# Moved blocks carried through device memory, and edge tiles staged before they are converted

## The chip, the cores and the metric

One core of one Trainium2 chip runs the whole program in a single launch. The metric is device time in microseconds (us), the median of several runs. The engines are PE (matrix products), DVE, ACT and POOL (elementwise work), and SP, which here does nothing but wait on semaphores and issue DMAs. POOL issues DMAs too, between its own instructions.

## What is computed

Two graph layers over 4096 nodes with 128 features: attention by cosine under an adjacency mask, then a mean over the neighbours with two weight matrices.

```python
def _L0_gnn_ref(x, adj, beta):
    norm2 = jnp.linalg.norm(x, axis=1, keepdims=True)
    cos = beta[0] * (x @ x.T) / (norm2 @ norm2.T + 1e-07)
    masked = cos + (1.0 - adj) * -1000000000.0
    return jax.nn.softmax(masked, axis=1) @ x
def _L1_gnn_ref(h, adj, W_self, W_neigh):
    deg = jnp.clip(jnp.sum(adj, axis=1, keepdims=True), 1.0)
    return h @ W_self + (adj @ h / deg) @ W_neigh
h = jnp.maximum(_layernorm(x, axis=-1), 0.0)
x = x + _L0_gnn_ref(h, adj, L0_gnn_beta)
h = jnp.maximum(_layernorm(x, axis=-1), 0.0)
x = x + _L1_gnn_ref(h, adj, L1_gnn_W_self, L1_gnn_W_neigh)
```

## The kernel before

The scores are symmetric, so each block of scores is computed once and used twice. The rows are cut into 8 row blocks `s` of 512, the columns into 16 column pairs `p` of 256 (two tiles of 128). `PAIR` lists the 72 pairs `(s, p)` in the order in which the main loop takes them, k = 0 to 71; the loop's step k is called iteration k below, on every engine. A row block begins at `FIRST` = 0, 16, 30, 42, 52, 60, 66, 70. For 56 pairs (`FAR`) the block lies off the diagonal and also serves the mirrored rows.

For each pair PE makes two chunks of scores (`score_product`, L1016, three products of 512 columns each) two iterations ahead of their use. ACT takes the exponent of each chunk twice (`exps`, L562 the 16-bit high half, L563 the 32-bit value in place). DVE subtracts (`low_part`, L794), and high and low half together make a "word" of 32 bits. POOL multiplies the words by the edge tile (`mask_near`, L428), and PE multiplies the result into the rows (`attend_near`, L1122 to L1125). For a far pair the words are also turned (transposed): for 43 pairs by PE (`turn`, L1027), then masked by DVE (`mask_far`, L805). PE's `attend_far` (L1097 to L1100) uses either kind.

The other 13 far pairs are "moved": 8, 12, 16, 21, 25, 29, 33, 37, 41, 45, 49, 53, 57. DVE transposes their words in blocks of 32x32 (`transpose_blocks`, L815, in iteration k-1), SP issues 16 DMAs from SBUF to SBUF that put the blocks into place (`move_blocks`, L355), and DVE masks the result (`mask_moved`, L826) some four pairs later, in the iteration before that of the pair that hosts it (`GUEST`; the host is nearly always the next moved pair).

What sets the order. Every engine runs its own written-out program and waits on semaphores. The scores use three PSUM banks in turn (`ring_free`): a score chunk waits until DVE has finished the low half of an earlier chunk. The words lie in two buffers, so ACT's `exps(k)` waits until pair k-2 has been masked, and turned or block-transposed. DVE's order within iteration k before is: low half of chunk 0 of pair k+2, `spill` (L841 or L846), `mask_far(k+1)`, `mask_moved`, `transpose_blocks(k+1)`, low half of chunk 1 of pair k+2; at the first iteration of a row block `new_rows` (L747 to L757) comes ahead of these and needs the rows of x loaded again (`load_x_again`, L345, on SP behind the moves).

Edge tiles come from device memory as 32-bit numbers and are kept as one byte each. Before, POOL issues both kinds as casting DMAs: the near tile (L420) and the mirrored far tile (L446), three iterations ahead.

After the loop (from about 345 us) comes the second layer's own part and then the aggregation over the stored edge tiles (L1142), which PE runs to the end.

Of the kernel before, what the change touches and what calls it, by code (L numbers as in the profile page):

```python
# [5 lines left out]
def gnn_program(nc, x_in, adj_in, beta_in, w_self_in, w_neigh_in, out):  # L6
# [6 lines left out]
    P = 128  # L13
    T = N // P
    ROWS = 512
# [50 lines left out]
    out_v = out.rearrange("(t p) d -> p t d", p=P)  # L66
    inv_row = nc.dram_tensor("inverse_norms", [N], fp32, kind="Internal").ap()

    ctx = ExitStack()
    with ctx:  # L70
# [9 lines left out]
        unit_t = sb("unit_t", [P, 2 * N], fp16)  # L80
        word = sb("word", [P, 2 * TILE], fp32)
# [180 lines left out]

        s_x = [sem(f"x_loaded{i}") for i in range(XP)]
# [3 lines left out]
        s_far_in = [sem(f"far_tile_loaded{i}") for i in range(4)]  # L267
# [24 lines left out]
        s_tab = sem("table_ready")  # L292
        s_scores = sem("score_chunk_ready")
# [5 lines left out]
        s_blocks = sem("blocks_transposed_by_vector")  # L299
        s_moved = sem("blocks_moved")  # L300
# [30 lines left out]
        @block.sync  # L331
        def _(sp):
            sp.dma_start(beta, beta_in.partition_broadcast(P)).then_inc(s_beta, 16)
            for i in range(XP):
                sp.dma_start(x_v3[:, TX * i:TX * (i + 1), 0:D], x_v[:, TX * i:TX * (i + 1), :]).then_inc(s_x[i], 16)

            def load_x_again(s):

                if s == NS - 1:
                    sp.wait_ge(s_pvt, NT - 1)  # L340
                    sp.dma_start(by_tile(x_last), x_v[:, s * TPS:(s + 1) * TPS, :]).then_inc(s_xr_last, 16)
                    return
                if s >= 1:
                    sp.wait_ge(s_evac, 2 * s)
                sp.dma_start(by_tile(x_again[:, :]), x_v[:, s * TPS:(s + 1) * TPS, :]).then_inc(s_xr, 16)  # L345

            def move_blocks(k):

                i = M_BEFORE[k]
                sp.wait_ge(s_blocks, i + 1)  # L350
                if i >= 1:
                    sp.wait_ge(s_far_m, i)
                for a in range(4):
                    for q in range(4):
                        sp.dma_start(slot[32 * a:32 * a + 32, 256 * q:256 * q + 256], packed32[32 * q:32 * q + 32, 256 * a:256 * a + 256]  # L355
                                     ).then_inc(s_moved, 16)

            sp.dma_start(w_in[:, 0:D], w_neigh_in).then_inc(s_w, 16)
            sp.dma_start(w_in[:, D:2 * D], w_self_in).then_inc(s_w, 16)
            for k in range(2, NP):  # L360
                if k in MOVED:
                    move_blocks(k)
                for again in range(NS):
                    if k == min(FIRST[again] + 8, NP - 1):
                        load_x_again(again)

            for g in range(NS - 1):
                sp.wait_ge(s_res, g + 1)
                sp.dma_start(out_v[:, g * TPS:(g + 1) * TPS, :], x_v3[:, g * TPS:(g + 1) * TPS, 0:D]).then_inc(s_out, 16)

            for a, b in ((T - TPS, T - 1), (T - 1, T)):
                sp.wait_ge(s_res, NS - 1 + b - (T - TPS))
                sp.dma_start(out_v[:, a:b, :], x_v3[:, a:b, 0:D]).then_inc(s_out, 16)
            sp.wait_ge(s_out, 16 * (NS + 1))
# [3 lines left out]
        def _(pool):  # L378
# [58 lines left out]
            def load_far(k):  # L437

                m = FAR_BEFORE[k]
                if m == FAR_BEFORE[FIRST[2]]:  # L440

                    pool.wait_ge(s_tab, NS - 1)
                    pool.wait_ge(s_tab_first, 1)
                    pool.wait_ge(s_mean, 1)
                    pool.wait_ge(s_wsplit, 1)
                pool.dma_start(far_adj(k, adj_t), adj_in[k + m + 1].rearrange("p (t c) -> p t c", t=TPS)  # L446
                               ).then_inc(s_far_in[m % 4], 16)
# [14 lines left out]
            load_far(FAR[0])  # L462
# [19 lines left out]
            for k in range(NP):  # L482
# [4 lines left out]
                if k + LEAD < NP:  # L487
                    load_near(k + LEAD)
                    if PAIR[k + LEAD][2]:
                        load_far(k + LEAD)  # L490
# [12 lines left out]
        def _(act):  # L503
# [34 lines left out]
            any_small = act.value_load(small_norm[0:1, :], min_val=0, max_val=1)  # L538

# [44 lines left out]
            def all_exps(general):  # L584

                for k in range(NP):
# [7 lines left out]
                    if k % 2 == 1 and (k + 1) // 2 < NS:  # L594
                        table_high((k + 1) // 2)
                    for s in range(EARLY):
# [37 lines left out]
        def _(dve):  # L634
# [162 lines left out]
            def mask_far(k):  # L797
# [3 lines left out]
                dve.wait_ge(s_far_in[m % 4], 16 * (m // 4 + 1))  # L801
# [8 lines left out]
            def transpose_blocks(k):  # L810

                dve.wait_ge(s_elo, 2 * k + 2)
                if M_BEFORE[k] >= 1:
                    dve.wait_ge(s_moved, 256 * M_BEFORE[k])
# [3 lines left out]
            def mask_moved(k):  # L818

                m, i = FAR_BEFORE[k], M_BEFORE[k]  # L820
                dve.wait_ge(s_moved, 256 * (i + 1))
                dve.wait_ge(s_far_in[m % 4], 16 * (m // 4 + 1))
# [50 lines left out]
            def attention(general):  # L873
# [11 lines left out]
                for k in range(NP):  # L885
# [20 lines left out]
                    if k + 1 in MOVED:  # L906
                        transpose_blocks(k + 1)
                    if k + 2 < NP:
                        low_part(k + 2, 1)
                    if k % 2 == 0 and 3 <= k // 2 + 2 < NS:  # L910
# [65 lines left out]
        def _(pe):  # L976
# [243 lines left out]
            pe.wait_ge(s_evac, 2 * NS)  # L1220
            for g in range(1, NS - 1):
# [79 lines left out]
```

## Time and profile before

| what | us |
|---|---|
| median of 3 runs (490.07 to 492.01) | 490.94 |
| profiled execution, whole | 489.97 |
| its span in the trace | 488.2 |
| PE busy in the span | 456.8 |
| DVE, ACT, POOL busy | 291.9, 262.5, 268.5 |

The profile has one execution: a row of a timeline gives the start in us, the duration, the engine and line, the operation, and in brackets the idle time before it and what ended it. A row of waits gives the total, how often, and the longest. Intervals of neighbouring instructions overlap a little, since an instruction starts before the last has drained, so a cost on an engine is better read from start to start.

### The profile page before, as it was taken

To read this page: it belongs to the slowest core of one execution; us is meant where nothing else is said; L and a number is where in the kernel's file an instruction comes from. 1 tells how busy PE (TensorE), PEld (TensorE's weight loads), DVE (VectorE), ACT (ScalarE), POOL (GpSimd) and SP (SyncE) were. 2 spreads that over 40 slices of the span, in tenths; PEclk is the share of its full clock that TensorE was granted. 3 is DMA by queue.
4 is the path that set the end of the run, shared out by engine and by line. 5 is a ranking of instruction groups with operands and counts; after the bars stand their busy time and mean duration, and the time that the engine had idled before them with its cause. 6 is when DMAs were issued, how large, how long until landed. Compare 5 with 4: busy or idle time off the path is not lost.

```text
span 488.2 us, 12291 instructions
## 1 busy us (share of the span) xinstructions
PE 456.8 (94%) x5096; PEld 378.2 (77%) x5096; DVE 291.9 (60%) x685; ACT 262.5 (54%) x409; POOL 268.5 (55%) x277
## 2 busy tenths in 40 slices
PE   0869998999998999998999989999998999999997
PEld 0748887887787887877878867877797888888886
DVE  5967656767767686767776776686766420122232
ACT  2999686757766567775686658667764000000000
POOL 3999787767975559774697668756562000000000
PEclk9999999999999999999999999999999999999999
DMA  7089888787998777995799869956600000000000
GB/s 183 1 61 66 62 64 101 69 83 76 74 127 84 59 81 67 112 109 51 80 87 88 102 64 89 109 60 50 81 3 2 3 23 21 23 23 23 23 23 21
DMA packets 63036, 30.86 MB, mean 63 GB/s; under 512 B 34560, under 2 KB 62976, under 8 KB 62976
## 3 DMA queue, kind: packets, MB, share of 16 engines
q0 software_dynamic: 39936, 16.79, 48.8%
q1 hardware_dynamic: 23040, 13.25, 9.9%
q8 instruction: 40, 0.66, 0.5%
q14 instruction: 20, 0.16, 0.1%
HBM read 71.43 MB, written 2.10 MB: 151 GB/s over the span
## 4 chain that ended last, share of the span: by engine, by line
PE 70%; DVE 12%; SPq 4%; ACT 4%; POOL 4%; issue 3%; DMA 3%; DVEq 0%; ACTq 0%; POOLq 0%
PE ps L1142 22%; PE ps L1016 13%; PE ps L1027 6%; PE ps L1125 5%; PE ps L1122 5%; PE ps L1124 4%; PE ps L1097 4%; PE ps L1100 4%; PE ps L1099 4%; SPq L355 4%; DVE far L826 2%; DVE word L794 2%; DVE packed L815 2%; ACT word L562 2%; DVE x_sb L757 1%
## 5 line engine op out<-in xcount | busy, mean ns | idle before, releaser
L428 POOL TENSOR_TENSOR near<-word,adj_t 128x1024 f32<-128x1024 f32 x72 | 145.1, 2015 | 87.1 <-DVE word L794 84.3
L562 ACT ACTIVATE word<-ps,small 128x512 f16<-128x512 f32 x144 | 135.6, 942 | 97.4 <-PE ps L1016 76.2
L794 DVE TENSOR_TENSOR word<-ps,word 128x512 f16<-128x512 f32 x144 | 105.7, 734 | 78.6 <-ACT ps L563 78.4
L1016 PE MATMUL ps<-unit_t 128*128 128x512 f16 x432 | 107.7, 379 | 8.7 <-DVE word L794 7.0
L1142 PE MATMUL ps<-table,adj_t 128*128 128x257 f16 x1024 | 114.7, 274 | 0.0
L1142 PEld LDWEIGHTS ps<-table,adj_t 128*128 128x128 fp8e4 x1024 | 100.0, 98 | 13.6
L563 ACT ACTIVATE ps<-ps,small 128x512 f32<-128x512 f32 x144 | 107.5, 746 | 0.0
L1122 PE MATMUL ps<-table,near 128*128 128x129 f16 x576 | 102.6, 219 | 2.5 <-POOL near L428 1.4
L1125 PE MATMUL ps<-table,near 128*128 128x129 f16 x576 | 102.9, 222 | 0.0
L1124 PE MATMUL ps<-table,near 128*128 128x128 f16 x576 | 102.6, 219 | 0.0
L1097 PE MATMUL ps<-table,far 128*128 128x129 f16 x448 | 79.9, 219 | 1.2 <-DVE far L826 0.9
L1100 PE MATMUL ps<-table,far 128*128 128x129 f16 x448 | 80.0, 222 | 0.0
L1099 PE MATMUL ps<-table,far 128*128 128x128 f16 x448 | 79.8, 219 | 0.0
L1016 PEld LDWEIGHTS ps<-unit_t 128*128 128x128 f16 x432 | 38.0, 98 | 47.3 <-DVE word L794 17.8
L1122 PEld LDWEIGHTS ps<-table,near 128*128 128x128 f16 x576 | 57.1, 99 | 5.5 <-DVE x_sb L757 1.7
L805 DVE TENSOR_TENSOR far<-ps,adj_t 128x1024 f32<-128x1024 f32 x43 | 52.6, 1222 | 12.5 <-PE ps L1027 12.2
L1124 PEld LDWEIGHTS ps<-table,near 128*128 128x128 f16 x576 | 55.9, 97 | 1.7
L1125 PEld LDWEIGHTS ps<-table,near 128*128 128x128 f16 x576 | 56.3, 98 | 0.0
L1097 PEld LDWEIGHTS ps<-table,far 128*128 128x128 f16 x448 | 44.3, 99 | 10.8 <-DVE far L805 4.0
L1099 PEld LDWEIGHTS ps<-table,far 128*128 128x128 f16 x448 | 43.6, 97 | 3.8
L1027 PE MATMUL ps<-ident,word 128*128 128x128 f32 x344 | 44.7, 273 | 0.0
L1100 PEld LDWEIGHTS ps<-table,far 128*128 128x128 f16 x448 | 43.8, 98 | 0.0
(87 smaller groups left out, 449.4 us busy)
## 6 DMA issues: line engine op xcount, KB each, us to landing
adj_t<-in_adj_dram POOLq DMA_DIRECT2D x128, 128.0 KB, 4.7
moved_words<-packed SPq DMA_DIRECT2D x208, 32.0 KB, 3.5
x_sb<-in_x_dram SPq DMA_DIRECT2D x4, 512.0 KB, 6.6
x_again<-in_x_dram SPq DMA_DIRECT2D x7, 256.0 KB, 4.3
out_dram<-x_sb SPq DMA_DIRECT2D x7, 256.0 KB, 2.3
far<-in_x_dram SPq DMA_DIRECT2D x1, 256.0 KB, 5.1
out_dram<-x_sb SPq DMA_DIRECT2D x1, 192.0 KB, 2.0
adj_t<-in_L_gnn_W_neigh_dram SPq DMA_DIRECT2D x1, 64.0 KB, 5.3
```

Of the source, the lines that this page charges most:

```text
L428: pool.tensor_tensor(ring(near, k), ring(word, k), adj_t[:, near_adj(k)], ALU.mult).then_inc(s_near, 1)
L562: act.activation(half(word16, k, c, 0, HIGH, TPS), score(k, c), ACT.Exp, bias=exp_bias, scale=exp_scale)
L563: act.activation(score(k, c), score(k, c), ACT.Exp, bias=exp_bias, scale=exp_scale).then_inc(s_exp, 1)
L794: dve.tensor_tensor(half(word16, k, c, 0, LOW, TPS), score(k, c), half(word16, k, c, 0, HIGH, TPS), ALU.subtract).then_inc(s_elo, 1)
L1016: ins = pe.matmul(score(k, c), j, rows, start=i == 0, stop=i == 2)
L1097: pe.matmul(far_acc(c), high, tab(rows, D, TW), start=c == 0 and t == 0, stop=False, skip_group_check=True)
L1099: pe.matmul(far_acc(c, 0, D), high, tab(rows, 0, D), start=False, stop=False, skip_group_check=True)
L1100: last = pe.matmul(far_acc(c), low, tab(rows, D, TW), start=False, stop=t == TPS - 1, skip_group_check=True)
L1122: pe.matmul(acc(s, t), high, tab(rows, D, TW), start=first and c == 0 and t % 2 == 0, stop=False, skip_group_check=True)
L1124: pe.matmul(acc(s, t, 0, D), high, tab(rows, 0, D), start=False, stop=False, skip_group_check=True)
L1125: last = pe.matmul(acc(s, t), low, tab(rows, D, TW), start=False, stop=end and c == 1, skip_group_check=True)
L1142: return pe.matmul(ps[:, agg_bank(g, t), 0:TW], adj_t[:, at:at + P], tab(b), start=(b == 0), stop=(b == T - 1))
```

## The change

The moved words. `transpose_blocks` stands one iteration earlier, behind the second low half of its own pair. The 16 DMAs between two SBUF tensors are replaced by one store of the whole block into a tensor in device memory, `turned_blocks`, which has two halves used in turn, and four fetches from it. DVE's next block transpose waits for the store instead of for the moves. On SP the store of pair k stands at k+3 of its loop and the fetches at k+4.

The mirrored edge tiles. Each is loaded as it is, 32 bits wide, by SP into one of two places of a new buffer `stage` (a far tile with an even number into the first, with an odd one into the second), and converted from there into its bytes: the even ones by POOL (`convert_far`, after the masking of pair k-2 and the issue of a near tile), the odd ones by ACT (`convert`, after the exponents of pair k-1). SP's next load into the same place waits for that conversion. `mask_far` and `mask_moved` wait for the conversion instead of the DMA.

```diff
+    bounce = nc.dram_tensor("turned_blocks", [2, 4, P, ROWS // 2], fp32, kind="Internal").ap()
+        stage = sb("stage", [P, 2 * TILE], fp32)
+        def far_sem(m):
+            return s_adjt_a if m % 2 else s_adjt_p
-            def move_blocks(k):
-                i = M_BEFORE[k]
-                sp.wait_ge(s_blocks, i + 1)
-                if i >= 1:
-                    sp.wait_ge(s_far_m, i)
+            def load_far(k):
+                m = FAR_BEFORE[k]
+                sp.dma_start(stage[:, m % 2 * TILE:(m % 2 + 1) * TILE], adj_in[k + m + 1]).then_inc(s_far_in[m % 2], 16)
+            def store_blocks(k):
+                sp.wait_ge(s_blocks, M_BEFORE[k] + 1)
+                sp.dma_start(bounce[M_BEFORE[k] % 2].rearrange("a p x -> p a x"), packed32[:, :].rearrange("p (a x) -> p a x", a=4)).then_inc(s_stored, 16)
+            def fetch_blocks(k):
+                sp.wait_ge(s_stored, 16 * (M_BEFORE[k] + 1))
+                if M_BEFORE[k] >= 1:
+                    sp.wait_ge(s_far_m, M_BEFORE[k])
                 for a in range(4):
-                    for q in range(4):
-                        sp.dma_start(slot[32 * a:32 * a + 32, 256 * q:256 * q + 256], packed32[32 * q:32 * q + 32, 256 * a:256 * a + 256]
-                                     ).then_inc(s_moved, 16)
+                    sp.dma_start(slot[32 * a:32 * a + 32, :].rearrange("s (q x) -> s q x", q=4), bounce[M_BEFORE[k] % 2, a].rearrange("(q s) x -> s q x", q=4)
+                                 ).then_inc(s_moved, 16)
+            load_far(FAR[0])
+            load_far(FAR[1])
             for k in range(2, NP):
-                if k in MOVED:
-                    move_blocks(k)
+                m = FAR_BEFORE[k]
+                if PAIR[k][2] and m >= 2:
+                    sp.wait_ge(far_sem(m), m // 2)
+                    load_far(k)
+                if k - 3 in MOVED:
+                    store_blocks(k - 3)
+                if k - 4 in MOVED:
+                    fetch_blocks(k - 4)
...
-            def load_far(k):
+            def convert_far(k):
                 m = FAR_BEFORE[k]
+                pool.wait_ge(s_far_in[0], (m // 2 + 1) * 16)
-                pool.dma_start(far_adj(k, adj_t), adj_in[k + m + 1].rearrange("p (t c) -> p t c", t=TPS)
-                               ).then_inc(s_far_in[m % 4], 16)
+                pool.tensor_scalar(far_adj(k, adj_tb), stage[:, 0:TILE].rearrange("p (t c) -> p t c", t=TPS),
+                                   FP8_ONE, 0.0, ALU.mult, ALU.add).then_inc(s_adjt_p, 1)
-            load_far(FAR[0])
...
-                    if PAIR[k + LEAD][2]:
-                        load_far(k + LEAD)
+                if k + 2 < NP and PAIR[k + 2][2] and FAR_BEFORE[k + 2] % 2 == 0:
+                    convert_far(k + 2)
...
+            def convert(k):
+                m = FAR_BEFORE[k]
+                act.wait_ge(s_far_in[1], (m // 2 + 1) * 16)
+                act.activation(far_adj(k, adj_tb), stage[:, TILE:2 * TILE].rearrange("p (t c) -> p t c", t=TPS),
+                               ACT.Copy, scale=float(FP8_ONE)).then_inc(s_adjt_a, 1)
...
+                    if k + 1 < NP and PAIR[k + 1][2] and FAR_BEFORE[k + 1] % 2 == 1:
+                        convert(k + 1)
...
-                    dve.wait_ge(s_moved, 256 * M_BEFORE[k])
+                    dve.wait_ge(s_stored, 16 * M_BEFORE[k])
...
-                    if k + 1 in MOVED:
-                        transpose_blocks(k + 1)
                     if k + 2 < NP:
                         low_part(k + 2, 1)
+                    if k + 2 in MOVED:
+                        transpose_blocks(k + 2)
...
-    nc = _bacc.Bacc("TRN2", target_bir_lowering=False, num_devices=1, dynamic_dma_scratch_size=8192)
+    nc = _bacc.Bacc("TRN2", target_bir_lowering=False, num_devices=1, dynamic_dma_scratch_size=2048)
```

The last line gives up part of the memory that holds POOL's DMA descriptors, to make room for `stage`.

On DVE, in iterations 23 and 24, around the moved pairs 21 and 25. Before, the block transpose of pair 25 (L815) stands between the masking of pair 21 (L826) and the low half of pair 26's second chunk (L794):

```order
L846 TENSOR_TENSOR x_sb<-ps,x_sb 128x2x129 [waits far_pair_attended]
L805 TENSOR_TENSOR far<-ps,adj_t 128x1024 [waits far_pair_attended,far_tile_loaded0,words_transposed]
L794 TENSOR_TENSOR word<-ps,word 128x512 [waits exp_chunk_ready] x2
L846 TENSOR_TENSOR x_sb<-ps,x_sb 128x2x129 [waits far_pair_attended]
L826 TENSOR_TENSOR far<-moved_words,adj_t 128x1024 [waits far_pair_attended,far_tile_loaded1,blocks_moved]
L815 STREAM_TRANSPOSE packed<-word 128x1024 [waits blocks_moved,word_chunk_ready]
L794 TENSOR_TENSOR word<-ps,word 128x512 [waits exp_chunk_ready]
L861 TENSOR_TENSOR unit_t<-ps,unit_t 128x512 [waits h2_high_ready]
```

Now the same stretch (L855 is the transpose, L866 the masking, L834 the low half):

```order
L886 TENSOR_TENSOR x_sb<-ps,x_sb 128x2x129 [waits far_pair_attended]
L845 TENSOR_TENSOR far<-ps,adj_t 128x1024 [waits far_pair_attended,far_adj_by_gpsimd,words_transposed]
L834 TENSOR_TENSOR word<-ps,word 128x512 [waits exp_chunk_ready]
L855 STREAM_TRANSPOSE packed<-word 128x1024 [waits blocks_stored,word_chunk_ready]
L834 TENSOR_TENSOR word<-ps,word 128x512 [waits exp_chunk_ready]
L886 TENSOR_TENSOR x_sb<-ps,x_sb 128x2x129 [waits far_pair_attended]
L866 TENSOR_TENSOR far<-moved_words,adj_t 128x1024 [waits far_pair_attended,far_adj_by_scalar,blocks_moved]
L834 TENSOR_TENSOR word<-ps,word 128x512 [waits exp_chunk_ready]
L901 TENSOR_TENSOR unit_t<-ps,unit_t 128x512 [waits h2_high_ready]
```

The transpose went up over the masking, the spill and one low half, and the second low half now follows the masking at once.

On POOL, at the loop's start, around the masking of near pairs 0 and 1. Before (L446 issues the far tile):

```order
L446 DMA adj_t<-in_adj_dram 128x4x256
L411 TENSOR_SCALAR adj_t<-adj_t 128x16 [waits norm2_ready]
L416 TENSOR_TENSOR adj_t<-adj_t,small 128x8 [waits norm2_scaled]
L416 TENSOR_TENSOR adj_t<-adj_t,small 128x8
L428 TENSOR_TENSOR near<-word,adj_t 128x1024 [waits near_tile_loaded0,word_chunk_ready]
L420 DMA adj_t<-in_adj_dram 128x1024
L446 DMA adj_t<-in_adj_dram 128x4x256
L428 TENSOR_TENSOR near<-word,adj_t 128x1024 [waits near_tile_loaded1,word_chunk_ready]
```

Now (L472 converts a far tile from the stage, L453 masks):

```order
L436 TENSOR_SCALAR adj_t<-adj_t 128x16 [waits norm2_ready]
L441 TENSOR_TENSOR adj_t<-adj_t,small 128x8 [waits norm2_scaled]
L441 TENSOR_TENSOR adj_t<-adj_t,small 128x8
L453 TENSOR_TENSOR near<-word,adj_t 128x1024 [waits near_tile_loaded0,word_chunk_ready]
L445 DMA adj_t<-in_adj_dram 128x1024
L472 TENSOR_SCALAR adj_t<-stage 128x4x256 [waits far_tile_loaded0]
L453 TENSOR_TENSOR near<-word,adj_t 128x1024 [waits near_tile_loaded1,word_chunk_ready]
```

One far issue ahead of the first masking is gone, and a conversion stands where the second was.

On ACT, at iterations 2 and 3. Before:

```order
L562 ACTIVATE word<-ps,small 128x512 [waits score_chunk_ready]
L563 ACTIVATE ps<-ps,small 128x512
L562 ACTIVATE word<-ps,small 128x512 [waits score_chunk_ready,near_words_masked]
L563 ACTIVATE ps<-ps,small 128x512
L529 ACTIVATE table<-adj_t 128x4x128
```

Now (L600 and L601 are the exponents, L575 the conversion); the rows up to the conversion belong to pair 2:

```order
L600 ACTIVATE word<-ps,small 128x512 [waits score_chunk_ready]
L601 ACTIVATE ps<-ps,small 128x512
L575 ACTIVATE adj_t<-stage 128x4x256 [waits far_tile_loaded1]
L600 ACTIVATE word<-ps,small 128x512 [waits score_chunk_ready,near_words_masked]
L601 ACTIVATE ps<-ps,small 128x512
L554 ACTIVATE table<-adj_t 128x4x128
```

A conversion, with a wait for its load, stands between the exponents of pair 2 and those of pair 3.

## Rows read from the trace of the kernel before

**Rows 1.** The page: the chain that ended last, by line
```profile
PE ps L1142 22%; PE ps L1016 13%; PE ps L1027 6%; PE ps L1125 5%; PE ps L1122 5%; PE ps L1124 4%; PE ps L1097 4%; PE ps L1100 4%; PE ps L1099 4%; SPq L355 4%; DVE far L826 2%; DVE word L794 2%; DVE packed L815 2%; ACT word L562 2%; DVE x_sb L757 1%
```

**Rows 2.** PE's waits, whole span: total us, times, longest us
```profile
PE ps L1016 <- DVE word L794: 7.0, 7, 1.6
PE ps L1122 <- POOL near L428: 1.4, 2, 0.9
PE ps L1122 <- DVE x_sb L757: 1.0, 1, 1.0
PE ps L1097 <- DVE far L826: 0.9, 3, 0.5
```

**Rows 3.** PE's waits in 73-76, 148-152, 281-286, 209-213, 319-322 us
```profile
PE ps L1016 <- DVE word L794: 1.3, 1, 1.3
PE ps L1016 <- DVE word L794: 1.4, 1, 1.4
PE ps L1016 <- DVE word L794: 1.6, 1, 1.6
PE ps L1051 <- DVE word L794: 0.4, 1, 0.4
PE ps L1016 <- DVE word L794: 0.3, 1, 0.3
```

**Rows 4.** DVE's timeline, 145 to 152 us
```profile
147.62 1.22 DVE L826 TENSOR_TENSOR far<-moved_words,adj_t 128x1024 f32<-128x1024 f32 x1
148.76 1.24 DVE L815 STREAM_TRANSPOSE packed<-word 128x1024 f32<-128x1024 f32 x1
149.92 0.69 DVE L794 TENSOR_TENSOR word<-ps,word 128x512 f16<-128x512 f32 x1
```

**Rows 5.** DVE's timeline, 107 to 114 us
```profile
108.61 1.24 DVE L815 STREAM_TRANSPOSE packed<-word 128x1024 f32<-128x1024 f32 x1
111.58 1.13 DVE L757 SCALAR_TENSOR_TENSOR x_sb<-ps,small,x_again 128x128 f32<-128x128 f32 x4
```

**Rows 6.** Waits of ACT and of DVE, whole span
```profile
ACT word L562 <- PE ps L1016: 76.2, 50, 3.2
ACT word L562 <- DVE packed L815: 19.9, 10, 2.7
DVE word L794 <- ACT ps L563: 78.4, 74, 2.3
```

**Rows 7.** ACT's timeline, 200 to 212 us, and SP's, 300 to 320 us
```profile
206.66 0.93 ACT L562 ACTIVATE word<-ps,small 128x512 f16<-128x512 f32 x1 [2.47 <-DVE packed L815]
301.83 10.55 SPq L355 DMA_DIRECT2D moved_words<-packed  x16
```

**Rows 8.** The loop, 28 to 345 us: length, busy time of each engine
```profile
28.00:345.00 317.00, 305.15 (x3710) 247.00 (x3710) 222.62 (x370) 223.57 (x329) 233.88 (x225) 1.00 0.83 79
```

**Rows 9.** POOL's timeline, 18 to 82 us
```profile
30.49 2.00 POOL L428 TENSOR_TENSOR near<-word,adj_t 128x1024 f32<-128x1024 f32 x1
32.44 0.63 POOL L420 DMA_DIRECT2D adj_t<-in_adj_dram  x1
33.07 0.76 POOL L446 DMA_DIRECT2D adj_t<-in_adj_dram  x1
33.85 2.02 POOL L428 TENSOR_TENSOR near<-word,adj_t 128x1024 f32<-128x1024 f32 x1
```

**Rows 10.** ACT's timeline, 18 to 82 us: a copy of half the size
```profile
24.59 0.62 ACT L529 ACTIVATE table<-adj_t 128x512 f16<-128x512 f32 x1
45.32 0.93 ACT L562 ACTIVATE word<-ps,small 128x512 f16<-128x512 f32 x1 [0.33 <-PE ps L1016]
```

**Rows 11.** DVE's timeline, 124 to 130 us, and POOL's, 124 to 128 us
```profile
125.21 2.31 DVE L826 TENSOR_TENSOR far<-moved_words,adj_t 128x1024 f32<-128x1024 f32 x1
124.43 2.01 POOL L428 TENSOR_TENSOR near<-word,adj_t 128x1024 f32<-128x1024 f32 x1
```

**Rows 12.** DMA issues: KB each, median us from issue to landing
```profile
x_sb<-in_x_dram SPq DMA_DIRECT2D x4, 512.0 KB, 6.6
```

More of the change, by code:

```diff
@@ L266, in gnn_program @@
         s_near_in = [sem(f"near_tile_loaded{i}") for i in range(4)]
-        s_far_in = [sem(f"far_tile_loaded{i}") for i in range(4)]
+        s_far_in = [sem(f"far_tile_loaded{i}") for i in range(2)]
         s_xr = sem("x_loaded_again")
@@ L292, in gnn_program @@
         s_tab = sem("table_ready")
+        s_adjt_p = sem("far_adj_by_gpsimd")
+        s_adjt_a = sem("far_adj_by_scalar")
         s_scores = sem("score_chunk_ready")
@@ L299, in gnn_program @@
         s_blocks = sem("blocks_transposed_by_vector")
+        s_stored = sem("blocks_stored")
         s_moved = sem("blocks_moved")
@@ L538, in _ @@
             any_small = act.value_load(small_norm[0:1, :], min_val=0, max_val=1)
+            def convert(k):
+                m = FAR_BEFORE[k]
+                act.wait_ge(s_far_in[1], (m // 2 + 1) * 16)
+                if m == FAR_BEFORE[FIRST[2]] + 1:
+                    act.wait_ge(s_tab, NS - 1)
+                    act.wait_ge(s_tab_first, 1)
+                    act.wait_ge(s_mean, 1)
+                    act.wait_ge(s_wsplit, 1)
+                act.activation(far_adj(k, adj_tb), stage[:, TILE:2 * TILE].rearrange("p (t c) -> p t c", t=TPS),
+                               ACT.Copy, scale=float(FP8_ONE)).then_inc(s_adjt_a, 1)
             def load_inverse_norms(k):
@@ L800, in mask_far @@
                 dve.wait_ge(s_turn, n + 1)
-                dve.wait_ge(s_far_in[m % 4], 16 * (m // 4 + 1))
+                dve.wait_ge(far_sem(m), m // 2 + 1)
                 at = ORDER.index(k)
@@ L820, in mask_moved @@
                 m, i = FAR_BEFORE[k], M_BEFORE[k]
-                dve.wait_ge(s_moved, 256 * (i + 1))
-                dve.wait_ge(s_far_in[m % 4], 16 * (m // 4 + 1))
+                dve.wait_ge(s_moved, 64 * (i + 1))
+                dve.wait_ge(far_sem(m), m // 2 + 1)
                 at = ORDER.index(k)
@@ L1220, in _ @@
             pe.wait_ge(s_evac, 2 * NS)
+            pe.wait_ge(s_adjt_p, NT // 2)
+            pe.wait_ge(s_adjt_a, NT // 2)
             for g in range(1, NS - 1):
```

## The prediction

> **What bounds the kernel now.** I read the table of busy times first: PE is busy 456.8 of 488.2 us, and none of its work changes. So the change can win only time in which PE stands still, and not all of that: what lies before 25 us and behind 345 us is not touched. The view to read next is therefore PE's own waits [rows 2]. The reader is to see how little is there: some 7 us for low halves of words (L794), 1.4 for near tiles at the start, 1.0 for rows evacuated, 0.9 for moved words. The chain of waits says otherwise at first sight: SP's move DMAs (L355) hold 4% of it, some 19 us [rows 1]. That is no prize. The chain goes back through whatever released the last step, and while it runs along SP, PE has other work queued.
>
> Third, the same waits by stretch [rows 3]: 1.3 us at 73, 1.4 at 148 (and the same row once more at 225), 1.6 at 281, 0.4 at 209, 0.3 at 319. Fourth, what DVE does at such a place [rows 4]: it masks moved words, then transposes the next moved pair's blocks, and only then makes the low half for which PE waits. From start to start the transpose takes 148.76 to 149.92, 1.16 us.
>
> **The change part by part.**
>
> *The transpose moved up.* Thirteen transposes of 1.16 us leave the place ahead of a low half. PE feels it where it was waiting:
> - At 111 us the evacuation of row block 0 (L757, at 111.58) stands behind a transpose (108.61) [rows 5], and PE waits 1.0 us for it [rows 2]. All goes: 1.0.
> - At 148 and 225 PE waits 1.4 each, of which the transpose is 1.16: 2.3 together; a quarter of a microsecond each stays, since the masking is still ahead.
> - At 281 the transpose of pair 53 now falls in iteration 51, just ahead of row block 3's evacuation, which delays the same low half. Between 0 and 1.16; I take half, 0.6.
> - At 73 nothing: that low half waits for words turned by PE. The 1.3 stays, as do the 0.9 for L826, where the masking itself follows the exponents of a short iteration.
>
> Its new place must be hidden. Behind the second low half DVE next waits for ACT's exponents: 74 such waits of 78.4 us in all, 1.06 each [rows 6], so a transpose of 1.16 mostly fits. Nothing else is queued there except at 281, counted above. ACT gains too: it waited 10 times, 19.9 us, for a transpose before it could refill a word buffer [rows 6]; these waits shorten or go.
>
> *One store and four fetches.* At 206.66 ACT had waited 2.47 us for a transpose that had itself waited behind late moves [rows 7], and PE lost 0.4 at 209; that goes. SP needed 10.55 us for 16 issues [rows 7], 0.66 each; five issues are 3.3. At 301.83 the rows of x for an evacuation were queued behind the 16, and PE lost 0.3 at 319; they now stand far ahead: 0.3. The new path has two landings in a row instead of one. The nearest row for half a megabyte is 6.6 us (four loads at once) [rows 12]; 6.6 for the store, 6.6 for the fetches and 3.3 of issues make 16.5, against five iterations of 317/72 = 4.4 us [rows 8] from the transpose to the masking, 22. I cost it at nothing; were a landing 3 us longer, the masking would begin to wait.
>
> Gains: 1.0 + 2.3 + 0.6 + 0.4 + 0.3 = **4.6 us** (4.0 to 5.2).
>
> *POOL.* It loses 56 issues of 0.76 and gets 28 conversions of 128x1024. No row shows one. It reads one stream where L428 reads two in 2.0 us [rows 9]: between 1.0, half of it, and 2.0; I take the middle, 1.5, as the output is a byte, which no row of POOL writes. Then 42 us are exchanged for 42, in an engine with 83 us idle in the loop [rows 8]. Only at the start is POOL on the path: near tile 1 is masked at 33.85, behind a far issue of 0.76 [rows 9], and PE waits for it (1.4 in two waits, rows 2). A conversion there instead costs 0.2 to 1.2, taken 0.7; the far issue dropped ahead of near tile 0 gives back up to 0.76, taken 0.3. Net **0.4 lost** (-0.5 to 1.2).
>
> The Trainium skill, GPSIMD Engine Reference, section "4.1 Engine selection", calls GpSimd roughly line-rate on one-input operations; with one element per cycle at its 1.2 GHz I estimate 0.9 us and a small fixed part, by which the start would lose nothing. No run here shows it yet.
>
> *ACT.* It gets 28 conversions. A copy of half the size takes 0.62 [rows 10], so one lies between 0.62 and 1.24; I take 1.05, nearer the upper end as the size doubles. That is 29 us into 317 - 224 = 93 us of idle [rows 8]. Behind each conversion the next pair's exponents are queued, then DVE's low half, then PE. In the steady loop ACT waits 50 times, 76.2 us, for scores, 1.5 each [rows 6], so it fits. The exception is the start: ACT has no idle time until 45.32 [rows 10], and the conversion ahead of pair 3's exponents goes through: 0 to 1.05, taken 0.3 since PE is then late by POOL anyway. For the loop another 0.3 (0 to 3). **0.6 lost.**
>
> *A conversion beside a masking.* At 125.21 the masking of moved words took 2.31 us instead of 1.22 [rows 4, 11]: POOL's L428 ran from 124.43 to 126.44 and held it up. At 147.62 POOL issued a DMA and masked nothing, and there it took 1.22. Conversions come where issues were, so up to 13 maskings could lose 1.1. By the order of POOL's work a conversion stands beside only two of them (hosts 12 and 53), where the transpose has just gone away: 0, bounds 0 to 3.
>
> The Trainium skill, SBUF — State Buffer, section "Who interferes with whom", says why: a DVE instruction with two SBUF inputs and a GpSimd instruction that reads SBUF exclude each other for the whole instruction, while descriptor writing is not in that rule. Rows 11 agree. It speaks against this half of the change.
>
> *The smaller descriptor memory* I cost at nothing: SP takes 56 of POOL's 128 loads away.
>
> Sum: -4.6 + 0.4 + 0.6 = -3.6. The profiled execution took 489.97 (488.2 and 1.8 around it), so 486.4; its time lies 1.0 below the median, which becomes 490.94 - 3.6 = **487.3 us**.
>
> **The rivals.**
>
> *More comes free.* ACT's 19.9 us of waits end, everything behind ACT runs earlier, and the waits that I left also go. All PE waits in the loop are the five of rows 3, the second 1.4, the 1.0 and the 0.9: 8.3. Less a start that costs nothing: 482.6. Against it: what remains stands behind PE's own turns and scores.
>
> *Nothing moves.* The released time is lost again: the transpose now delays the next low half wherever ACT is early, the start loses 1.2 + 1.0, ACT's conversions lose 2 more. -4.6 + 4.2: 490.5.
>
> *Slower: POOL becomes the bound.* If a conversion on POOL, with its change from 32 bits to a byte, is far from line rate: POOL is busy 233.9 in the loop, 41 of it far issues, leaving 193 [rows 8, 9]. It fills the 317 us at (317 - 193)/28 = 4.4 us per conversion. At 5 us it needs 333: 16 more, 507. For it: no row of this size; against: its two-input row takes 2.0. ACT's new wait for its load is a smaller case of the same sign: a stage is refilled only behind its last conversion, two far pairs earlier (8.8 us), and landing must stay below that less 2; 6.6 just does [rows 12]. Were it 8, ACT would wait about 1 us at 28 places, a third of them on PE's path: 487.3 + 9 = 496.
>
> **How the numbers follow.** Forecast 0.48, more comes free 0.12, nothing moves 0.30, slower 0.10. A change below about 0.5%, 2.45 us, can't be told from none here; the first two make faster: 0.60, the third same: 0.30, slower 0.10. The forecast with its bounds runs from 485 to 490. The range must take in most of the two neighbours as well: 482.5 to 491.5, leaving out the slower case and a few hundredths.
>
> **What would show it.** Right: PE's waits for low halves at 148 and 225 fall to some 0.3, the one for the evacuation at 111 goes, the one at 73 stays; ACT's waits for transposes drop far below 19.9; conversions near 1.5 on POOL and 1.05 on ACT; PE's wait for near tiles at the start up by about half a microsecond. Wrong: conversions on POOL above 4 us; ACT or DVE waiting for a stage or for moved words; several maskings above 2 us; new PE waits of the same size right behind the old places.

## The result, and the profile after

The changed kernel takes 488.75 us (median of 7 runs, 487.26 to 489.13), against 490.94 for the kernel before in the same session: ratio 0.9955, 95% interval 0.9941 to 0.9969. It is 2.2 us faster; 487.3 was forecast. One of the seven runs of the kernel before took 1212.1 us; without it the median is 490.92. The profiled execution took 487.26, its span is 485.4.

The page of the changed kernel: busy times, DMA queues, chain by line, DMA issues (KB each, median us to landing).

```profile
PE 456.6 (94%) x5096; PEld 378.9 (78%) x5096; DVE 293.6 (60%) x685; ACT 288.2 (59%) x437; POOL 257.3 (53%) x249
...
q1 hardware_dynamic: 35472, 49.42, 33.5%
q0 software_dynamic: 10368, 9.44, 24.5%
...
PE ps L1182 22%; PE ps L1056 15%; PE ps L1067 8%; PE ps L1165 6%; PE ps L1137 5%; PE ps L1162 5%; PE ps L1164 5%; PE ps L1140 5%; PE ps L1139 5%; ACT word L600 2%; DVE far L866 2%; ACT ps L601 2%; DVE word L834 1%; DVE adj_t L689 1%; DMA x_sb<-in_x_dram 1%
...
stage<-in_adj_dram SPq DMA_DIRECT2D x56, 512.0 KB, 5.4
...
turned_blocks<-packed SPq DMA_DIRECT2D x13, 512.0 KB, 4.6
moved_words<-turned_blocks SPq DMA_DIRECT2D x52, 128.0 KB, 4.2
...
x_again<-in_x_dram SPq DMA_DIRECT2D x7, 256.0 KB, 5.9
```

SP's 4% of the chain [rows 1] is gone, and the time is only 0.45% less: this share was no prize. PE's work is what it was. ACT has 26 us more work, POOL 11 us less.

The change shifted the lines: L1016 is now L1056 (scores), L794 L834 (low half), L815 L855 (transpose), L826 L866 (masking of moved words), L757 L797 (evacuation), L1122 L1162, L1097 L1137. PE's waits, whole span, to be laid beside [rows 2]:

```profile
PE ps L1056 <- DVE word L834: 3.8, 6, 1.3
PE ps L1106 <- DVE table L910: 2.2, 2, 1.1
...
PE ps L1162 <- POOL near L453: 1.5, 2, 0.8
PE ps L1137 <- DVE far L866: 1.1, 3, 0.6
```

The waits for low halves fell from 7.0 to 3.8 and the 1.0 for the evacuation is gone. But there is a row that the kernel before did not have: 2.2 us, in two waits, for the second layer's table (L910).

Where the time went shows best at PE's scores. The table gives how far the profiled execution of the changed kernel stands from that of before when PE begins the first score product of a pair (worked out from the starts of L1056 and L1016, 432 rows each, six to a pair; a minus is a gain):

| at (us of before) | step in between | what it answers to |
|---|---|---|
| 25.6 | -0.62 | ahead of the loop |
| 44 | +0.70 | the start |
| 114 | -1.14 | evacuation of row block 0 (and +0.11 on the way, behind the masking at 88.64) |
| 130 | -0.29 | masking beside POOL, [rows 11] |
| 148 to 156 | -0.39 | the first of the two waits of 1.4 |
| 195 to 215 | -0.77 | -0.64 at 209, where the moves were late; -0.13 at 195, which the transpose's place gives alone |
| 226 to 232 | +0.14 | -1.13 at the second wait of 1.4, +1.27 ahead of it |
| 252 to 272 | -0.32 | small |
| 282 to 288 | +0.17 | -1.12 at the wait of 1.6, +1.29 ahead of it |
| 304 | +0.18 | a masking of moved words held up longer beside POOL, 1.63 us for 1.43 |
| 325 | -0.37 | x's rows no longer behind 16 moves |
| 357 | sum -2.70 | the loop alone: -2.08; steps under 0.1 are left out above |

The start at 25.6 comes 0.5 to 0.6 earlier in nearly every profile of the runs below too, also of those without stages, so it belongs to the one execution of before. DVE's timeline in the changed kernel, 217 to 222 us, and PE's rows for L1106 show the +1.27 and the +1.29:

```profile
218.47 0.72 DVE L834 TENSOR_TENSOR word<-ps,word 128x512 f16<-128x512 f32 x1
219.23 1.25 DVE L855 STREAM_TRANSPOSE packed<-word 128x1024 f32<-128x1024 f32 x1
220.40 0.38 DVE L909 SCALAR_TENSOR_TENSOR x_sb<-ps,x_sb 128x256 f32<-128x256 f32 x1
220.71 0.41 DVE L910 SCALAR_TENSOR_TENSOR table<-ps,table 128x256 f16<-128x256 f32 x1
...
221.17 0.28 PE L1106 MATMUL ps<-w_parts,unit_t 128*128 128x256 f16 x1 [1.10 <-DVE table L910]
...
277.48 0.28 PE L1106 MATMUL ps<-w_parts,unit_t 128*128 128x256 f16 x1 [1.11 <-DVE table L910]
```

In iteration 39 the second layer's rows (`second_rows`, L909 and L910) stood right behind the second low half. The transpose for pair 41 now stands ahead of them, and PE's next product needs them. The same happens at 277.48 in iteration 51, with the transpose for pair 53.

DVE and POOL around the first of the two waits of 1.4, 140 to 150 us:

```profile
144.22 1.04 POOL L472 TENSOR_SCALAR adj_t<-stage 128x1024 uint8<-128x1024 f32 x1 [2.97 <-DMA stage<-in_adj_dram]
145.24 2.02 POOL L453 TENSOR_TENSOR near<-word,adj_t 128x1024 f32<-128x1024 f32 x1
...
146.54 1.80 DVE L866 TENSOR_TENSOR far<-moved_words,adj_t 128x1024 f32<-128x1024 f32 x1
148.26 0.71 DVE L834 TENSOR_TENSOR word<-ps,word 128x512 f16<-128x512 f32 x1
```

The transpose is gone from here, compare [rows 4]. But POOL waited 2.97 us for its load, its masking came late and fell beside the masking of moved words, which took 1.80 instead of 1.22. So 0.39 came free instead of 1.1.

The start: ACT's timeline, 35 to 38 us, and one row of DVE's.

```profile
35.24 0.82 ACT L601 ACTIVATE ps<-ps,small 128x512 f32<-128x512 f32 x1
35.90 1.14 ACT L575 ACTIVATE adj_t<-stage 128x1024 uint8<-128x1024 f32 x1
36.84 1.02 ACT L600 ACTIVATE word<-ps,small 128x512 f16<-128x512 f32 x1
...
38.49 0.74 DVE L834 TENSOR_TENSOR word<-ps,word 128x512 f16<-128x512 f32 x1 [1.65 <-ACT ps L601]
```

ACT has no idle time there; its first conversion goes through to DVE and on to PE. POOL's part is small: near tile 0 is ready 0.2 earlier, since an issue ahead of it is gone, and near tile 1 is ready 0.3 later behind POOL's conversion. PE's waits for near tiles 0 and 1, first in the fastest run below, which has no stages (L1129 is L1162 there), then in the changed kernel:

```profile
32.10 0.22 PE L1129 MATMUL ps<-table,near 128*128 128x129 f16 x1 [0.90 <-POOL near L435]
...
35.40 0.23 PE L1129 MATMUL ps<-table,near 128*128 128x129 f16 x1 [0.48 <-POOL near L435]
```

```profile
31.81 0.22 PE L1162 MATMUL ps<-table,near 128*128 128x129 f16 x1 [0.71 <-POOL near L453]
...
35.41 0.23 PE L1162 MATMUL ps<-table,near 128*128 128x129 f16 x1 [0.77 <-POOL near L453]
```

### The profile page after: what moved, and what is told of

It reads as the page before. It is cut to its first block, busy times and chain, and to the rows that moved or that the text cites. A ratio compares the mean times of both kernels' runs of the same rounds, so it can differ in the third digit from the quotient of the medians.

```text
span 485.4 us, 12207 instructions
## 1 busy us (share of the span) xinstructions
PE 456.6 (94%) x5096; PEld 378.9 (78%) x5096; DVE 293.6 (60%) x685; ACT 288.2 (59%) x437; POOL 257.3 (53%) x249
## 4 chain that ended last, share of the span: by engine, by line
PE 80%; DVE 9%; ACT 5%; issue 3%; POOL 2%; DMA 1%; SPq 0%; ACTq 0%; DVEq 0%; POOLq 0%
PE ps L1182 22%; PE ps L1056 15%; PE ps L1067 8%; PE ps L1165 6%; PE ps L1137 5%; PE ps L1162 5%; PE ps L1164 5%; PE ps L1140 5%; PE ps L1139 5%; ACT word L600 2%; DVE far L866 2%; ACT ps L601 2%; DVE word L834 1%; DVE adj_t L689 1%; DMA x_sb<-in_x_dram 1%
## 5 line engine op out<-in xcount | busy, mean ns | idle before, releaser
L453 POOL TENSOR_TENSOR near<-word,adj_t 128x1024 f32<-128x1024 f32 x72 | 145.0, 2014 | 91.9 <-DVE word L834 88.9
L600 ACT ACTIVATE word<-ps,small 128x512 f16<-128x512 f32 x144 | 136.6, 949 | 66.7 <-PE ps L1056 65.1
L834 DVE TENSOR_TENSOR word<-ps,word 128x512 f16<-128x512 f32 x144 | 106.1, 737 | 76.0 <-ACT ps L601 75.8
L1056 PE MATMUL ps<-unit_t 128*128 128x512 f16 x432 | 107.5, 379 | 5.7 <-DVE word L834 3.8
L601 ACT ACTIVATE ps<-ps,small 128x512 f32<-128x512 f32 x144 | 108.7, 755 | 0.0
L1162 PE MATMUL ps<-table,near 128*128 128x129 f16 x576 | 102.6, 219 | 1.7 <-POOL near L453 1.5
L1137 PE MATMUL ps<-table,far 128*128 128x129 f16 x448 | 79.9, 219 | 1.6 <-DVE far L866 1.1
L1056 PEld LDWEIGHTS ps<-unit_t 128*128 128x128 f16 x432 | 38.1, 98 | 44.1 <-DVE word L834 14.4
L1162 PEld LDWEIGHTS ps<-table,near 128*128 128x128 f16 x576 | 57.0, 99 | 4.7 <-POOL near L453 1.8
L1137 PEld LDWEIGHTS ps<-table,far 128*128 128x128 f16 x448 | 44.3, 99 | 11.1 <-DVE far L845 4.2
```

The lines of the kernel that those rows point to most:

```text
L453: pool.tensor_tensor(ring(near, k), ring(word, k), adj_t[:, near_adj(k)], ALU.mult).then_inc(s_near, 1)
L600: act.activation(half(word16, k, c, 0, HIGH, TPS), score(k, c), ACT.Exp, bias=exp_bias, scale=exp_scale)
L601: act.activation(score(k, c), score(k, c), ACT.Exp, bias=exp_bias, scale=exp_scale).then_inc(s_exp, 1)
L834: dve.tensor_tensor(half(word16, k, c, 0, LOW, TPS), score(k, c), half(word16, k, c, 0, HIGH, TPS), ALU.subtract).then_inc(s_elo, 1)
L1056: ins = pe.matmul(score(k, c), j, rows, start=i == 0, stop=i == 2)
L1137: pe.matmul(far_acc(c), high, tab(rows, D, TW), start=c == 0 and t == 0, stop=False, skip_group_check=True)
```

## The experiments

All times are medians against the kernel before, which took 490.9 to 491.1 us beside each group, so they can be compared with one another.

**Was it the second layer's rows?** In the changed kernel, the transpose behind them, at the end of the iteration:

```diff
                     if k + 2 < NP:
                         low_part(k + 2, 1)
-                    if k + 2 in MOVED:
-                        transpose_blocks(k + 2)
...
                         if after in (1, 2):
                             second_rows(g, after - 1)
+                    if k + 2 in MOVED:
+                        transpose_blocks(k + 2)
```

> The changed kernel with one move: the block transpose stands at the very end of DVE's iteration, behind the second layer's two steps (L909, L910 there), and no longer ahead of them. Theory: in iterations 39 and 51 those steps now wait 1.16 us behind a transpose, and PE waits 1.1 us for each (at 220 and 276 us of the changed kernel); with the transpose last both waits go, 488.75 - 2.2 = 486.5 us, ratio to before 0.991. Rival: what holds the gain back is the conversions on ACT and POOL, spread over the loop, and the place of the transpose matters little: 488.3 to 489.2.

Measured: 486.75 us, ratio 0.9913 (0.9895 to 0.9930). The time is near the first theory's, with 2.0 us won for 2.2. Both waits for L910 are gone, but not both losses: the transpose of pair 53 now stands ahead of row block 3's evacuation, and PE waits there, so the step of +1.29 is still +1.14. By the steps at the two places the move is worth 1.27 + 0.15 = 1.4. Without the 16 moves and the stages, the same move gives 1.4 by the medians too (485.88 to 484.48, further below). Where the other 0.6 comes from is not shown. Waits of PE, then of ACT:

```profile
PE ps L1162 <- DVE x_sb L797: 1.2, 1, 1.2
...
ACT adj_t L575 <- DMA stage<-in_adj_dram: 3.0, 2, 2.6
```

**Does a later fetch clear the queue at 148?** The changed kernel with

```diff
-                if k - 4 in MOVED:
-                    fetch_blocks(k - 4)
+                if k - 5 in MOVED:
+                    fetch_blocks(k - 5)
```

> The changed kernel with one move: SP issues the four fetches one step later in its loop, behind the load of the next far tile, so that this load no longer waits for a store to land. Theory: at 144 us POOL waited 3.0 us for a tile that stood behind the fetches on SP, masked its near tile late, and that ran into the masking of moved words on DVE (1.80 us instead of 1.21); PE's wait at 148 falls from 0.8 to about 0.3 and POOL's waits for the stage from 3.2 to below 1: 488.75 - 0.6 = 488.2. Rival: the load itself is slow (8.2 us to landing there, beside other traffic) and POOL still waits 2 us or more: no difference.

Measured: 490.72 us, 0.9994 (0.9978 to 1.0010). Neither: it is 2.0 us slower than the changed kernel. POOL's longest wait for a stage fell from 3.0 to 1.4, but its waits still sum to 3.1, and 0.1 of the 0.6 came free at 148. ACT's waits rose from 2.8 to 7.4 us. SP's timeline around the worst of them, and ACT's row:

```profile
250.73 1.88 SPq L372 DMA_DIRECT2D moved_words<-turned_blocks  x4
252.65 0.43 SPq L354 DMA_DIRECT2D x_again<-in_x_dram  x1
253.13 5.30 SPq L359 DMA_DIRECT2D stage<-in_adj_dram  x2
...
263.17 1.06 ACT L575 ACTIVATE adj_t<-stage 128x1024 uint8<-128x1024 f32 x1 [3.14 <-DMA stage<-in_adj_dram]
```

The stage's load of 253.13 landed after 10.0 us. Ahead of it in the queue stand four fetches and a load of x again (L354). At 195.1 the same sequence stands once more, and ACT waits 2.16 us at 204.57.

**The place of the transpose alone.** The kernel before, with the transpose moved as in the change, and nothing else:

```diff
-                    if k + 1 in MOVED:
-                        transpose_blocks(k + 1)
                     if k + 2 < NP:
                         low_part(k + 2, 1)
+                    if k + 2 in MOVED:
+                        transpose_blocks(k + 2)
```

> The kernel before with only the transpose moved to where the change has it; the 16 moves and POOL's far loads stay as they were. Theory: nearly all of the change's gain is this move: 1.15 at 111, 1.15 at 148, 0.6 at 210 and 0.3 at 320 go, while 225 and 281 are paid back by the two waits of 1.1 at the second layer's steps: 490.94 - 3.1 = 487.8, at or a little under the whole change. Rival: the staging and the one store carry the gain, and this gives 490 or more.

Measured: 488.27 us, 0.9947 (0.9929 to 0.9964). This one edit gives what the whole change gives. Its waits show the two losses as well (L870 is L910 of the changed kernel):

```profile
PE ps L1016 <- DVE word L794: 3.6, 7, 1.3
PE ps L1066 <- DVE table L870: 2.2, 2, 1.1
```

**All but the place.** The changed kernel with the transpose in its old place (the reverse of this diff).

> The changed kernel with the transpose put back to its old place (one iteration later, ahead of the second low half); staging, store and fetches stay. Theory: what is left of the gain is the late moves' share, 0.6 at 210 and 0.5 at 320, less some tenths at the start: 490.94 - 0.9 = 490.0, not to be told from before. Rival: staging and the store carry the gain: 488.8.

Measured: 493.03 us, 1.0043 (1.0028 to 1.0057): slower than the kernel before by 2.1, which neither theory had. ACT's waits:

```profile
ACT word L600 <- DVE packed L855: 12.3, 8, 2.7
...
ACT adj_t L575 <- DMA stage<-in_adj_dram: 5.2, 5, 2.0
```

**Which half costs it?** The kernel before with the store and four fetches alone, transposes in the old place:

> The kernel before, with the store and the four fetches alone; transposes in their old place, no stages. Together with the run of the changed kernel whose transposes stand in the old place (493.03 us) it splits the 2.1 us that the rest of the change costs. Theory (the stages cost all of it and more): 490.2 us, 0.7 below the kernel before. Rival (the store and fetches cost it): 492 to 493 us, with the transpose of the next moved pair or the masking waiting for landings.

Measured: 488.57 us, 0.9956 (0.9940 to 0.9973). The store and fetches gain 2.3 us, more than the 0.7 expected. From here to 493.03 the difference is the stages, with the smaller descriptor memory that makes room for them: they cost 4.5 us with the transposes in their old place. In the two traces the difference is 2.8, of which 0.7 by 44 us, 0.9 at 114 and 0.7 at 148; ahead of the last two ACT waits 1.9 us at 105 and 2.0 at 141 for a stage.

**The stages undone in the changed kernel.** POOL issues the far tiles as before; store, fetches and the transpose's new place stay.

> The changed kernel without its stages: transposes behind the second low half, one store and four fetches, POOL's issues of the far tiles as before. Theory (the stages cost 0.7 us at the start through ACT's first conversion, and 1 to 1.5 where loads land late): 488.75 - 0.7 - 1.5 = 486.5 us or less, down to 485.6, the 484.5 of the run with the last place and the store, and 1.1 for one of the two waits on the second layer's table. Rival (with the transposes at this place the stages are covered, and cost only where the transposes are late): 488.0 to 488.7 us.

Measured: 485.88 us, 0.9896 (0.9881 to 0.9910). The stages cost 2.9 us in the changed kernel. This kernel also has the larger descriptor memory again, whose size was not tried alone; POOL's issue of a near tile takes 0.60 us on average and 0.78 at most with either size, so no cost of it shows there. In the two traces the difference is 1.4: +0.6 by 44 us, +0.1 at 91, +0.75 at 147 to 153, +0.2 at 300, and -0.3 at 129, where the dropped issues had put POOL beside a masking [rows 11]. What the medians show beyond that isn't in these two profiles.

**The last place without stages.** The kernel before with the transpose at the iteration's end; and the same with the store and the fetches.

> The kernel before, with the block transpose alone moved, to the end of iteration k-2, behind the second layer's rows; POOL still issues the far tiles, and the 16 moves stay. Theory (the place of the transpose is the whole gain, and the two waits of 1.1 us for the second layer's table are given back by the later place): 490.9 - 2.6 - 2.0 = 486.3 us. Rival (the 2.0 us of the run with the last place came only together with the stages): 488.3 us, as with the transpose behind the second low half.

> As the run before this one, and also one store and four fetches in place of the 16 moves; no stages, POOL issues the far tiles. Theory (the stages are what costs, the store and the fetches give the 0.4 at 209 us and the 0.3 at 319 us): 485.6 us, below the same kernel with the moves. Rival (two landings in a row cost, and the stages cost little): 487.5 to 488.5 us.

Measured: 487.41 us, 0.9928 (0.9911 to 0.9945), and 484.48 us, 0.9870 (0.9849 to 0.9891). The first lies between its two theories: of the 2.0 us, 0.9 come without the stages (1.4 where the store and the fetches are there too). The second is better than either expected, and faster than both kernels of this study: by 6.4 us than the one before, by 4.3 than the changed one.

**The transpose of pair 53 by itself.** The last kernel, with

```diff
                         low_part(k + 2, 0)
+                    if k + 1 in MOVED and k in FIRST:
+                        transpose_blocks(k + 1)
...
-                    if k + 2 in MOVED:
+                    if k + 2 in MOVED and k + 1 not in FIRST:
                         transpose_blocks(k + 2)
```

> As the run with the last place and the store (484.48 us), but the transpose of pair 53 one iteration later, behind the evacuation of row block 3 and the first low half. Theory (that transpose is the whole of PE's wait of 1.2 us for the rows at 276 us, and of 0.5 for the low half behind it): 484.5 - 1.2 = 483.3 us, or 482.8 with the 0.5. Rival (ACT, which may not refill the word buffer before this transpose, waits instead): 484.5 us.

Measured: 484.48 us, 0.9868 (0.9853 to 0.9882): no gain. The wait for the rows is gone, -1.13 at 278 us, and at 283 the low half of the second chunk, now behind transpose and masking, takes +1.14. The rival had the time right and the place wrong: it is not ACT that waits. PE's waits in the loop, whose first row was 3.3 us with a longest of 1.3 without this edit:

```profile
PE ps L1025 <- DVE word L801: 4.4, 6, 1.7
PE ps L1131 <- POOL near L435: 1.4, 2, 0.9
PE ps L1106 <- DVE far L833: 0.9, 3, 0.5
```

**Why loads land late at 128 to 137.** The first experiment's kernel, with two loads of x again two iterations sooner:

```diff
-                    if k == min(FIRST[again] + 8, NP - 1):
+                    if k == min(FIRST[again] + (6 if again in (1, 4) else 8), NP - 1):
```

> The changed kernel with the transposes at the iteration's end (486.75 us), and two of the loads of x again (row blocks 1 and 4) issued two iterations sooner, so that they don't stand between the store of a moved pair and the next far tiles. Theory (at 128 to 137 us that load, 512 KB, makes the stage's loads land in 8 to 9 us, ACT waits 2.6 us for one, and PE loses 1.2 at 147): 486.75 - 1.2 = 485.5 us. Rival (the loads are late because of the fetches ahead of them in the same queue): 486.5 to 487 us, ACT's wait still there.

Measured: 485.56 us, 0.9894 (0.9879 to 0.9908). The theory holds to a tenth, though that load is 256 KB, not the 512 that the expectation says. Of the two loads moved, only the one at 128 us shows. Along PE's scores the two traces differ in one place, -1.25 at 148. DMA issues in 128 to 140 us, first without this edit, then with it:

```profile
stage<-in_adj_dram SPq DMA_DIRECT2D x2, 512.0 KB, 8.8
...
x_again<-in_x_dram SPq DMA_DIRECT2D x1, 256.0 KB, 8.8
```

```profile
stage<-in_adj_dram SPq DMA_DIRECT2D x3, 512.0 KB, 7.4
```

ACT's 3.0 us of waits for a stage became 0.5. The four fetches are still there at 134, so they alone were not what held ACT. The run with the later fetch fits this: that edit put fetches and a load of x right behind one another twice, at 193 and 250 us, and its two losses against the changed kernel, 1.3 and 3.9 us, lie behind these, at 213 and 269.

**The start.** The first experiment's kernel, with ACT's first conversion one pair later:

```diff
-                    if k + 1 < NP and PAIR[k + 1][2] and FAR_BEFORE[k + 1] % 2 == 1:
+                    if k == 3:
+                        convert(3)
+                    if k >= 3 and k + 1 < NP and PAIR[k + 1][2] and FAR_BEFORE[k + 1] % 2 == 1:
                         convert(k + 1)
```

> The changed kernel with the transposes at the iteration's end (486.75 us), and ACT's first conversion (pair 3) behind the exponents of pair 3 instead of pair 2, when ACT has idle time soon. Theory (this one conversion on ACT is the loss of 0.7 us at 35 to 44 us): 486.1 us, with PE's two new waits at 39 and 40 us gone. Rival (POOL's conversion ahead of near tile 1 is the loss): 486.75 us.

Measured: 486.64 us, 0.9909 (0.9891 to 0.9926), no gain in the sum. In the trace the theory's step is there, -0.56 by 44 us. Then 1.4 are lost by 55, because the stage came free later and its next load with it (ACT's row). At 148 this execution is 1.1 better again, its load having landed earlier there, and at 272 it is 0.5 worse.

```profile
47.00 1.06 ACT L575 ACTIVATE adj_t<-stage 128x1024 uint8<-128x1024 f32 x1 [1.67 <-DMA stage<-in_adj_dram]
```

So ACT's conversion cost most of the start, 0.56 of 0.68; the 0.12 that stay are POOL's, -0.2 at near tile 0 and +0.3 at near tile 1. The kernel has two stages, and the next load waits for a later conversion.

**How much of ACT's conversions is covered.** The changed kernel with each of them done twice:

> The changed kernel with each of ACT's 28 conversions done twice, the first time into a spare buffer: 28 x 1.08 = 30 us more work on ACT. Theory (a conversion on ACT is covered by ACT's waits for scores, 65 us over the loop, and only a few of them are on PE's path): 489 to 491 us, with the loads that are refilled later as part of it. Rival (a third of the conversions stand on PE's path): 28/3 x 1.08 = 10 us more, 499 us.

Measured: 492.80 us, 1.0040 (1.0024 to 1.0057), 4.05 over the changed kernel, 1.8 above the theory's upper end and 6 below the rival. Of 30 us more work 4 reach the end, about one part in seven. The two traces lie further apart, 6.5 us: 1.0 at the start, 2.0 at 137 to 154 where loads are late, the rest in steps of 0.2 to 0.5.

## Why the prediction was right, and where it was wrong

The time lies 1.45 us above the forecast and well inside the range. But one step was false, and two terms of the sum were too small, with opposite signs. That the time came so near is in part luck: by the medians the place gave 1.3 less than forecast, the store and the fetches 1.6 more, and the stages took 1.9 more.

*The transpose moved up: right where its old place was, false where its new place is.* At 111 the forecast had 1.0 and the trace shows 1.14; at 225 and 281 the old waits lost 1.13 and 1.12, and at 73 nothing came, as said. The step that failed is "Nothing else is queued there except at 281". In iterations 39 and 51 the second layer's rows were queued there, and PE waits for them: +1.27 and +1.29 in front of just those two places, so that of 1.16 + 0.6 nothing is left there. The two runs on the transpose's place show it. At 281 the evacuation, which the prediction did name, is the next in line: 1.2 as soon as the rows are out of the way. For the place as a whole the forecast had 1.0 + 2.3 + 0.6 = 3.9; moved alone it gave 2.6.

*One store and four fetches: right in sign, mis-sized.* Forecast 0.4 + 0.3. By the traces the store alone gives 0.46 at 215 and 0.37 at 325, so both places were right. The medians give 2.3. The landings, 4.6 and 4.2, are short of the 6.6 that was taken, and costing them at nothing was right. With the transposes moved up, the store gives at three further places, 0.47 at 207, 0.57 at 264 and 0.39 at 302: PE waits five times, 1.5 us, for moved words with the moves, and three times, 0.9, with the store.

*The stages: mis-sized, about 1.0 for 2.9.* At the start the sum was 0.7, and 0.70 was lost; that it fits is luck, as the prediction gave 0.4 of it to POOL and 0.3 to ACT, and it is 0.12 and 0.58. For the rest it had 0.3 on ACT and nothing on POOL. The wait of POOL at 141 and the masking beside it cost 0.75 there; that POOL could wait for a load was in no term. The value rested on 6.6 us for a landing; the median is 5.4, but the two loads in the crowded stretch take 8.2. The small rival named this, "were it 8, ACT would wait about 1 us at 28 places": it was above 8 at 2 of 56, and ACT waited 5 times, 2.8 us. Waits in the changed kernel, ACT's and POOL's:

```profile
ACT word L600 <- PE ps L1056: 65.1, 44, 3.2
...
ACT adj_t L575 <- DMA stage<-in_adj_dram: 2.8, 5, 1.5
```

```profile
POOL adj_t L472 <- DMA stage<-in_adj_dram: 3.2, 2, 3.0
```

ACT's 19.9 us of waits for a transpose [rows 6] are gone, as forecast. They were not worth PE's time by themselves: ACT now waits less for scores and works more.

*The conversions.* The forecast was right for ACT and too high for POOL. Groups of instructions by line: busy us, mean ns of one.

```profile
L575 ACT ACTIVATE adj_t<-stage 128x1024 uint8<-128x1024 f32 x28 | 30.2, 1079 | 2.8 <-DMA stage<-in_adj_dram 2.8
...
L472 POOL TENSOR_SCALAR adj_t<-stage 128x1024 uint8<-128x1024 f32 x28 | 29.7, 1062 | 4.3 <-DMA stage<-in_adj_dram 3.2
```

ACT's 1.08 was taken as 1.05. POOL's 1.06 was taken as 1.5, the middle of 1.0 and 2.0; it is at the lower end, and POOL as the bound was never near. The estimate from the Trainium skill, GPSIMD Engine Reference, section "4.1 Engine selection" (0.9 us and a small fixed part), was the better one. By it POOL would lose nothing at the start; the trace shows 0.12.

*A conversion beside a masking.* It happens once in the clear: at 88.64 the masking of moved words took 2.02 us (DVE, then POOL):

```profile
88.64 2.02 DVE L866 TENSOR_TENSOR far<-moved_words,adj_t 128x1024 f32<-128x1024 f32 x1
...
88.53 1.06 POOL L472 TENSOR_SCALAR adj_t<-stage 128x1024 uint8<-128x1024 f32 x1
```

This agrees with the rule of the Trainium skill, SBUF — State Buffer, section "Who interferes with whom", that was named for it. It cost PE 0.1: the first product that takes this tile began at 90.72, 0.1 late against the run without stages. At the other place that the prediction named, ahead of host 53, POOL ran nothing beside the masking, and it took 1.21. The 13 maskings together went from 17.1 to 17.9 us only; what hurt most was the one at 146, beside POOL's own masking and not a conversion.

In sum: place and store together are worth 5.0 us (488.75 - 2.9 against 490.9), the stages take 2.9 back. The forecast had 4.6 and 1.0. The result lies between it and the rival "nothing moves" (490.5). Its mechanism, released time lost again at the transpose's new place, is what happened in iterations 39 and 51, though it named the next low half, and the second layer's rows were hit; its price, 4.2, was added up from the start and ACT's conversions and had nothing for the new place. Two of the signs named for being wrong came: ACT waited for a stage, and PE had new waits of the same size beside the old places.

## What to carry to other kernels

An operation moved off a critical place has to be followed at its new place in every iteration, the rare ones too: write down what stands behind it there, the second layer's few rows as well, and who waits for those. A transfer's median says little about the loads that matter; they were late where a store, fetches and a periodic load fall into the same few microseconds, and moving that periodic load by two iterations gave 1.2 us. Of a change with three parts each should be tried alone: here two gained 2.3 and 2.6 us, and the third took 2.9 back, or 4.5 where the transposes stood in their old place, so that a part's price depends on the others.

## What the runs showed that was not expected

Runs of kernels that carry neither the 16 moves nor the stages agree far better: 484.43 to 484.49, 484.43 to 484.80 and 485.77 to 485.89 us in 4 runs each, and 488.54 to 489.28 in 6. The kernel before spread from 489.50 to 492.42 over 23 runs, the changed one from 487.26 to 489.13, and the one with the later fetch from 489.14 to 493.08. So one profile of such a kernel needn't be typical: the changed kernel's is its fastest run, 1.5 us under its median, and that of before is 1.0 under. That is where the gains by trace and by median differ (0.9 and 2.3 us for the store alone; 1.4 and 2.9 for the stages). That the spread comes from when these transfers land is argued from which kernels have it; no run shows it by itself.
